# Contractions with 64 rows left, run over 128 rows with zeros in one operand, in a transformer block on one core

## The chip, the cores and the metric

The kernel runs on one core of a Trainium2 chip. The metric is the device time of one execution in microseconds, the median of a few runs. The profile is of one further execution. Engines are named as in the profile: PE is TensorE's matmul, PEld its weight load, DVE is VectorE, ACT ScalarE, POOL GpSimd and SP SyncE.

## The reference

The input x is 2 x 2048 tokens of width 576. A condition vector of width 576 for each batch entry gives six modulation vectors, and a 64 x 64 rotation.

```python
ada = silu(cond) @ w_ada + b_ada      # shift_a, scale_a, gate_a, shift_f, scale_f, gate_f
x = x + gate_a * attn(modulate(ln(x), shift_a, scale_a))        # 16 heads of width 36, w_qkv, w_proj
h = modulate(ln(x), shift_f, scale_f)
x = x + gate_f * (gelu(h @ w_fc1 + b_fc1) @ w_fc2 + b_fc2)      # hidden width 2304
U, _ = qr(P)                          # 576 x 64
R = expm(skew(silu(cond) @ W.T + b))  # 64 x 64 for each batch entry
out = x + ((x @ U) @ R - x @ U) @ U.T
```

Everything is in float32.

## The kernel before

The width 576 is four chunks of 128 features and one chunk of 64, KC = 5 chunks in all. `rows(c)` is 128 for the first four and 64 for the last. A contraction over the width is therefore a group of matmuls into one PSUM bank, of which the last has only 64 rows in both operands.

The program is a row of blocks, and no engine starts one before all have ended the one ahead: `setup` (weights, modulation, the matrix exponential), `qkv`, `attention`, `projection` and `mlp`. In the last two and in `qkv`, tokens go in 8 blocks of 512 (NBLK = 8). Every engine's instructions are written out by hand in program order, and semaphores order them between engines.

Most of the large products split each float32 operand into a high and a low part that are stored as float32r (F32R tiles), and sum three products: high with high, high with low, low with high. `split_passes` lists them. For the chunk of 64, the low part of the weight (or of w2) lies in rows 64 to 127 of the same tile as the high part, so the third product is folded into the first. Such a group has 14 matmuls: four times three of 128 rows, one of 128 rows for the last chunk, and one of 64 rows that multiplies the high weight by the low input. The 64-row one stands last:

```python
    c = KC - 1
    return passes + [(w_hi(c, P), x_hi(c, P)), (w_hi(c, rows(c)), x_lo(c, rows(c)))]
```

It is used at three places:
- `qkv`, L582: the query and key features, QKT = 9 groups (m = 0 to 8) in each block of tokens. After each group with m > 0 PE runs one step of a small elimination (L587, plain float32), which waits for a row that DVE makes (L661, L662), and at some m four or eight transposes (L561).
- `projection`, L1372: 5 groups (m = 0 to 4) in each block. Around them PE transposes the attention output, the projected rows and the normalised rows (L1334, L1387, L1394, all plain float32).
- `mlp`, L1659, `hidden(n, f)`: one of FT = 18 groups of 128 hidden features in each block n of tokens. Between two of them stands the group of L1722 (`acc`), 14 matmuls over 128 rows that add hidden group f into the output. So a stage f is: `hidden(n, f+1)`, then a piece of the work on the block before (`rear(n-1, f)`), then `acc` of f.

The pieces of `rear` are in plain float32: f = 0 a fold (L1668), f = 1 the product with the 64-wide basis (L1674, five matmuls of 128 rows), f = 3 to 7 one matmul of 64 rows each that rotates back (L1683), f = 9 to 13 four transposes each (L1692, L1698). At f = 2, 8 and 14 to 17, and in all of the first block, nothing stands between `hidden` and `acc`.

The value product in `qkv` (L571) is plain float32, not split: for each block four token tiles by two halves, 8 groups of five matmuls, the last of 64 rows. A plain float32 matmul is two records in the profile; a float32r matmul is one.

SP starts the loads of the w2 ring (L1561, three slots) as stages end. DVE and POOL fill with zeros, at the start of a block, the parts of tiles that no data covers (L1738 to L1740).

Of the kernel before, what the change touches and what calls it, by code (L numbers as in the profile page):

```python
# [11 lines left out]
P = 128  # L12
# [3 lines left out]
RD = 64  # L16
# [80 lines left out]
def setup(nc, io, g):  # L97
# [8 lines left out]
    with ExitStack() as ctx:  # L106
# [90 lines left out]
        @block.gpsimd  # L197
        def _(pool):
            pool.memset(ident[:, :], 0.0).then_inc(ident_zero, 1)
            pool.wait_ge(ident_zero, 1)  # L200
            pool.affine_select(out=ident[:, :], in_=ident[:, :], compare_op=ALU.not_equal, fill=1.0,
                               base=0, pattern=[[-1, P]], channel_multiplier=1).then_inc(ident_ready, 1)
            ch = Chain(pool, const_s)

            ch.do(pool.memset(selb[:, :, :], 0.0))
            ch.do(pool.affine_select(out=selb[:, :, :], in_=selb[:, :, :], compare_op=ALU.not_equal, fill=1.0,
                                     base=0, pattern=[[-1, B], [0, VP]], channel_multiplier=1))
            ch.do(pool.memset(M[:, :], 0.0))
            ch.do(pool.memset(X2[:, :, :], 0.0))
            pool.memset(zpad[:, :], 0.0).then_inc(mask_ready, 1)  # L210

            ch.do(pool.memset(half_mask[:, :], 1.0))
            ch.do(pool.affine_select(out=half_mask[:, :], in_=half_mask[:, :], compare_op=ALU.not_equal, fill=0.5,
                                     base=0, pattern=[[-1, RD]], channel_multiplier=1))
            ch.do(pool.affine_select(out=half_mask[:, :], in_=half_mask[:, :], compare_op=ALU.is_ge, fill=0.0,
                                     base=0, pattern=[[1, RD]], channel_multiplier=-1))

            for m in (step, stepT):
                ch.do(pool.memset(m[:, :], 0.0))
                ch.do(pool.affine_select(out=m[0:RD, 0:RD], in_=m[0:RD, 0:RD], compare_op=ALU.not_equal, fill=1.0,  # L220
                                         base=-1, pattern=[[-1, RD]], channel_multiplier=1))
            ch.do(pool.memset(step[0:1, RD - 1:RD], 1.0))
            pool.memset(one[:, :], 1.0)

            pool.wait_ge(a_in, 8 * RD)
            pool.affine_select(out=Au[:, :, :], in_=Au[:, :, :], compare_op=ALU.is_gt, fill=0.0,
                               base=0, pattern=[[0, B], [1, RD]], channel_multiplier=-1).then_inc(upper_ready, 1)
# [189 lines left out]
def qkv(nc, io, g):  # L417
# [5 lines left out]
    with ExitStack() as ctx:  # L423
# [123 lines left out]
        @block.tensor  # L547
        def _(pe):
            s.give(pe, "v_done", "tr_done", "qk_done")
            s.wait(pe, "ones_ready", 1)  # L550
            s.wait(pe, "bias_in", 32)
            for h in range(2):
                last = pe.matmul(vp[h][:, 0:HALF], ones[:, :], bvr[:, h * HALF:(h + 1) * HALF], start=True, stop=True)
            last.then_inc(s["bvb_mm"], 1)
            s.wait(pe, "bvb_ready", 2)

            def transposes(n, c):

                s.wait(pe, "xm_ready", n * KC + max(0, c - 1))
                for t in range(TPB):  # L560
                    last = pe.transpose(tp[c % 2][:, t * P:(t + 1) * P], xn[:, t, c * P:(c + 1) * P], ident[:, :])  # L561
                last.then_inc(s["tr_done"], 1)

            def iteration(it, nxt):
                s.wait(pe, "xm_ready", it * KC + KC)
                for t in range(TPB):
                    for h in range(2):

                        s.wait(pe, "v_ready", it * 2 * TPB + max(0, 2 * t + h - 1))
                        for c in range(KC):  # L570
                            last = pe.matmul(vp[h][:, 0:HALF], xm[0:rows(c), c, t * P:(t + 1) * P],  # L571
                                             wv[0:rows(c), c, h * HALF:(h + 1) * HALF], start=(c == 0), stop=(c == KC - 1))
                        last.then_inc(s["v_done"], 1)
                s.wait(pe, "xs_ready", it * KC + KC)
                for m in range(QKT):

                    s.wait(pe, "lo_ready", it * QKT + max(0, m - RING + 1))
                    cols = slice(m * P, (m + 1) * P)
                    passes = split_passes(lambda c, k: wh[0:k, c, cols], lambda c, k: wl[0:k, c, cols],
                                          lambda c, k: xh[0:k, c, :], lambda c, k: xl[0:k, c, :])  # L580
                    for n, (w, xx) in enumerate(passes):
                        last = pe.matmul(qk[m % RING][:, :], w, xx, start=(n == 0), stop=(n == len(passes) - 1))  # L582
                    last.then_inc(s["qk_done"], 1)
                    if m:

                        s.wait(pe, "row_ready", it * ELIM + m)
                        pe.matmul(el[:, 0:ML + RD], step[:, :], M[:, 0:ML + RD], start=True, stop=True).then_inc(s["elim_mm"], 1)  # L587
                    if nxt:
                        if m == min(MOD_AFTER):
                            s.wait(pe, "xn_ready", it + 2)  # L590
                        for c in MOD_AFTER.get(m, ()):
                            transposes(it + 1, c)

            s.wait(pe, "stack_in", 32)
            s.wait(pe, "xn_ready", 1)
            for c in range(KC):
                transposes(0, c)
            with pe.Fori(0, NBLK - 1) as it:
                iteration(it, True)
            iteration(NBLK - 1, False)  # L600

        @block.vector
        def _(dve):
            s.give(dve, "xs_ready", "v_ready", "lo_ready", "elim_ready")
            dve.memset(ones[:, :], 1.0).then_inc(s["ones_ready"], 1)
            dve.memset(eps[:, :], LN_EPS)
            s.wait(dve, "bvb_ready", 2)

            def stats(n, t):
# [556 lines left out]
def split_passes(w_hi, w_lo, x_hi, x_lo):  # L1166

    passes = []
    for c in range(KC - 1):  # L1170
        passes += [(w_hi(c, P), x_hi(c, P)), (w_hi(c, P), x_lo(c, P)), (w_lo(c, P), x_hi(c, P))]
    c = KC - 1
    return passes + [(w_hi(c, P), x_hi(c, P)), (w_hi(c, rows(c)), x_lo(c, rows(c)))]

def projection(nc, io, g):
# [3 lines left out]
    with ExitStack() as ctx:  # L1180
# [227 lines left out]
        def _(dve):  # L1408
            s.give(dve, "xs_ready")
            dve.memset(eps[:, :], LN_EPS)  # L1410
            dve.memset(pT[tail:P, full, :], 0.0)

            def attention_lo(it):
                for c in range(KC):
# [66 lines left out]
def mlp(nc, io, g, out):  # L1481
# [6 lines left out]
    with ExitStack() as ctx:  # L1488
# [13 lines left out]
        hh = sb("hid_hi", [P, 2, BLK], F32R)  # L1502
        hl = sb("hid_lo", [P, 2, BLK], F32R)
        xo = sb("out_tok", [P, TPB, D])
        wT = sb("rotT", [RD, BLK])
        uri = sb("URI_cur", [P, KC, RD])
        gate = sb("gate_cur", [P, KC])
        b1 = sb("b_fc1", [P, FT])
# [1 line left out]
        hp = [psum(f"hid_ps{i}", [P, BLK]) for i in range(HR)]  # L1510
        side = psum("side_ps", [P, BLK])
        names = ("copy_ready fold_done b1_in x_in x2_in h_done g_ready hh_ready hs_ready y_done x3_ready cur_ready w_done wT_ready "
                 "r_done o_ready t_done xo_ready")
        s = Counts(sem, names.split(), ("g_ready", "hs_ready", "y_done", "w_done", "xo_ready"))
        st_out = Counts(sem, ["out_st"], ["out_st"], credit=16)
        w2_in = [sem(f"w2_in{i}") for i in range(WR)]
# [81 lines left out]
        def _(act):  # L1598
# [10 lines left out]
            def rear(r, f):  # L1609

                if f == ROT_AT:
                    s.wait(act, "w_done", r + 1)
                    act.activation(wT[:, :], side[0:RD, :], ACT.Copy).then_inc(s["wT_ready"], 1)
                if f == OUT_AT:

                    st_out.wait(act, "out_st", 16 * r)
                if OUT_AT <= f < OUT_AT + full:
                    t = f - OUT_AT
                    s.wait(act, "t_done", r * KC + t + 1)
                    act.activation(xo[:, t, 0:full * P], side[:, :], ACT.Copy).then_inc(s["xo_ready"], 1)  # L1620
                if f == OUT_AT + full:
                    s.wait(act, "t_done", r * KC + KC)
                    act.activation(xo[:, :, full * P:D], side[:, :].rearrange("p (t c) -> p t c", t=TPB)[:, :, 0:tail], ACT.Copy
                                   ).then_inc(s["xo_ready"], 1)
# [19 lines left out]
        def _(pe):  # L1644
# [17 lines left out]
            def rear(r, f):  # L1662
# [13 lines left out]
                if ADD_AT <= f < ADD_AT + KC:  # L1676

                    c = f - ADD_AT
                    if c == 0:
                        s.wait(pe, "wT_ready", r + 1)  # L1680
                    else:
                        s.wait(pe, "o_ready", r * KC + c)
                    pe.matmul(side[:, :], UT[:, c * P:(c + 1) * P], wT[:, :], start=True, stop=True).then_inc(s["r_done"], 1)  # L1683
                if OUT_AT <= f < OUT_AT + full:

                    t = f - OUT_AT
# [14 lines left out]
            def stage(n, prev, nxt):  # L1701
                for f in range(FT):
# [20 lines left out]
                                             start=(f == 0 and x == 0), stop=(f == FT - 1 and x == len(passes) - 1))  # L1723
                    last.then_inc(s["y_done"], 1)

            hidden(0, 0, first=True)
            stage(0, False, True)
            with pe.Fori(0, NBLK - 2) as i:
# [6 lines left out]
        def _(dve):  # L1735
# [1 line left out]

            dve.memset(x3[tail:P, :, full, :], 0.0)  # L1738
            dve.memset(oT[tail:P, full, :], 0.0)
            dve.memset(UT[:, D:KC * P], 0.0)  # L1740

            dve.tensor_tensor(fold[:, :], ident[:, 0:RD], ident[:, RD:P], ALU.add)

# [124 lines left out]
```

## Time and profile before

| what | value |
|---|---|
| time, median of 3 runs (lowest to highest) | 4208.93 us (4204.07 to 4209.95) |
| profiled execution, its own time | 4211.17 us |
| its span, first to last instruction | 4209.4 us |
| PE busy | 4025.3 us, 96% of the span |
| DVE, ACT, POOL busy | 2086.9, 1345.9, 108.3 us |
| TensorE clock granted, mean over the span | 0.973 of full |

The profile also says what each idle stretch of an engine waited for, lists groups of instructions by source line and shape, and prints instructions in order of time. In those rows a matmul's shape is written rows*columns of its weight, for example 64*128. A matmul's length holds its way through the array, which overlaps with the next; the start-to-start distance of two neighbours says what one costs PE.

### The profile page before, as it was taken

What the parts mean: (1) busy time and instruction counts of PE and PEld (TensorE: products, weight loads), DVE (VectorE), ACT (ScalarE), POOL (GpSimd) and SP (SyncE); (2) the same over time, 40 slices, a digit from 0 to 9 for tenths busy, and PEclk for the clock granted to TensorE, in tenths of its full rate; (3) what the DMA queues carried; (4) which work ended last, traced back from release to release, by engine and by line L of the source; (5) the groups of instructions that cost most, each with busy time, mean ns of one, the idle gap of its engine ahead of it and who ended that gap; (6) DMA issues with size and microseconds to landing.
All of it is one profiled execution on the core that took longest, in us unless ns stands there. A gap on an engine that the chain in (4) does not pass through costs nothing. (4 is left out here: it accounts for less than half of the span.)

```text
span 4209.4 us, 45415 instructions
## 1 busy us (share of the span) xinstructions
PE 4025.3 (96%) x16606; PEld 2384.5 (57%) x16606; DVE 2086.9 (50%) x4269; ACT 1345.9 (32%) x1588; POOL 108.3 (3%) x113
## 2 busy tenths in 40 slices
PE   5899989999999999999999999979969999999998
PEld 2566654454444444444444444436757777777775
DVE  4444438666666666666666666615521122211221
ACT  0111112444444444444444444434410111111111
POOL 0000000000000000000000000000000000000000
PEclk8899997999999999999999999989989999999998
DMA  5232231212112121121212212035553343433332
GB/s 160 82 112 92 81 110 45 62 44 59 37 45 61 42 61 36 47 61 42 62 27 55 59 44 62 4 120 190 196 194 120 114 125 90 125 125 125 95 108 68
DMA packets 237229, 356.29 MB, mean 85 GB/s; under 512 B 117747, under 2 KB 127987, under 8 KB 223382
## 3 DMA queue, kind: packets, MB, share of 16 engines
q1 hardware_dynamic: 236814, 354.24, 28.4%
q8 instruction: 93, 1.52, 0.2%
q14 instruction: 58, 0.48, 0.0%
q10 hardware_dynamic: 264, 0.05, 0.0%
HBM read 243.50 MB, written 109.89 MB: 84 GB/s over the span
## 5 line engine op out<-in xcount | busy, mean ns | idle before, releaser
L1082 DVE TENSOR_REDUCE max_parts<-shared 128x1 f32<-128x512 f32 x2048 | 1311.1, 686 | 605.7 <-PE shared L957 600.6
L890 ACT ACTIVATE probs<-scoresT 128x1024 f32<-128x1024 f32 x1024 | 982.0, 1023 | 931.3 <-PE scoresT L936 931.3
L949 PE MATMUL av<-probs,v_stat 128*64 128x512 f32 x4096 | 949.3, 600 | 0.0
L957 PE MATMUL shared<-k_stack,q_stack 108*128 108x512 f32 x2048 | 783.5, 436 | 2.4 <-DVE basis_step L1070 1.9
L936 PE MATMUL scoresT<-q_stack,k_stack 110*128 110x512 f32 x2048 | 680.8, 414 | 8.3 <-ACT probs L890 8.3
L957 PEld LDWEIGHTS shared<-k_stack,q_stack 108*128 108x128 f32 x2048 | 392.7, 192 | 405.5 <-issue 248.3
L949 PEld LDWEIGHTS av<-probs,v_stat 128*64 128x64 f32 x4096 | 265.7, 136 | 468.5 <-issue 421.2
L1749 DVE CAST hid_hi<-hid 128x512 fp32r<-128x512 f32 x144 | 61.5, 427 | 844.4 <-ACT hid L1607 844.4
L936 PEld LDWEIGHTS scoresT<-q_stack,k_stack 110*128 110x128 f32 x2048 | 359.4, 190 | 189.3 <-ACT probs L890 132.4
L1722 PE MATMUL acc<-hid_hi,w_ring 128*128 128x512 f32 x1296 | 428.4, 402 | 1.3 <-DMA w_ring<-w_lo_scratch 1.2
L1607 ACT ACTIVATE hid<-hid_ps,b_fc 128x512 f32<-128x512 f32 x144 | 99.1, 688 | 906.7 <-PE hid_ps L1659 906.7
L1659 PE MATMUL hid_ps<-mlp_x_hi,w_hi 128*128 (+1 forms) x720 | 281.2, 391 | 26.1 <-DMA mlp_x_lo<-xs_lo_scratch 26.1
L1722 PEld LDWEIGHTS acc<-hid_hi,w_ring 128*128 128x128 f32 x1296 | 243.1, 188 | 101.4 <-issue 47.8
L1659 PE MATMUL hid_ps<-mlp_x_lo,w_hi 128*128 (+3 forms) x720 | 297.2, 413 | 0.0
L1722 PE MATMUL acc<-hid_lo,w_ring 128*128 128x512 f32 (+1 forms) x720 | 281.8, 391 | 0.0
L1659 PE MATMUL hid_ps<-mlp_x_hi,w_lo 128*128 (+1 forms) x576 | 225.3, 391 | 0.0
L571 PE MATMUL vp<-wv,x_modT 128*128 128x288 f32 (+1 forms) x640 | 180.6, 425 | 8.4 <-DVE V_all L648 7.5
L1659 PEld LDWEIGHTS hid_ps<-mlp_x_lo,w_hi 128*128 128x128 f32 (+1 forms) x720 | 135.0, 187 | 75.1 <-issue 50.7
L1659 PEld LDWEIGHTS hid_ps<-mlp_x_hi,w_hi 128*128 128x128 f32 x720 | 135.8, 189 | 62.9 <-DMA mlp_x_lo<-xs_lo_scratch 26.5
L571 PEld LDWEIGHTS vp<-wv,x_modT 128*128 128x128 f32 (+1 forms) x640 | 110.9, 188 | 75.5 <-issue 44.7
L582 PE MATMUL qk<-x_modT_lo,wqk_hi 128*128 128x512 f32 (+1 forms) x360 | 149.4, 415 | 0.0
L582 PE MATMUL qk<-x_modT_hi,wqk_hi 128*128 128x512 f32 x360 | 149.0, 414 | 0.0
(240 smaller groups left out, 2725.8 us busy)
## 6 DMA issues: line engine op xcount, KB each, us to landing
w_ring<-w_hi_scratch SPq DMA_DIRECT2D x144, 288.0 KB, 2.6
w_ring<-w_lo_scratch SPq DMA_DIRECT2D x144, 256.0 KB, 3.3
q_stack<-q_hi_scratch SPq DMA_DIRECT2D x64, 288.0 KB
k_stack<-k_hi_scratch SPq DMA_DIRECT2D x64, 288.0 KB
x_blk<-in_x SPq DMA_DIRECT2D x9, 1152.0 KB, 6.7
w_part<-in_L_cond_w_fc SPq DMA_DIRECT2D x32, 324.0 KB, 4.4
w_hi_scratch<-w_part_hi SPq DMA_DIRECT2D x32, 324.0 KB, 5.2
w_lo_scratch<-w_part_lo SPq DMA_DIRECT2D x32, 324.0 KB, 5.1
```

Of the source, the lines that this page charges most:

```text
L571: last = pe.matmul(vp[h][:, 0:HALF], xm[0:rows(c), c, t * P:(t + 1) * P], wv[0:rows(c), c, h * HALF:(h + 1) * HALF], start=(c == 0), stop= ...
L582: last = pe.matmul(qk[m % RING][:, :], w, xx, start=(n == 0), stop=(n == len(passes) - 1))
L890: act.activation(pr[i % RING][:, :], sc[i % 2][:, :], ACT.Exp, scale=SCALE).then_inc(exp_done, 1)
L936: last = pe.matmul(sc[i % 2][:, x * 512:(x + 1) * 512], k[u][0:STK + 2, m * P:(m + 1) * P], q[u][0:STK + 2, qb * QB + x * 512:qb * QB + (x ...
L949: last = pe.matmul(av[x * VW:(x + 1) * VW, :], vst[n % 2][:, m, :], pr[i % RING][:, x * 512:(x + 1) * 512], start=(m == 0), stop=(m == KT ...
L957: pe.matmul(bk[:, :], q[u][0:STK, qt * P:(qt + 1) * P], k[u][0:STK, kc * MAXW:(kc + 1) * MAXW], start=True, stop=True).then_inc(use_done, 1)
L1082: dve.tensor_reduce(mxp[:, qt, kc:kc + 1], bk[:, :], op=ALU.max, axis=AX.X).then_inc(use_free, 1)
L1607: act.activation(hb[:, f % 2, :], hp[f % HR][:, :], ACT.Gelu_apprx_tanh, bias=b1[:, f:f + 1]).then_inc(s["g_ready"], 1)
L1659: last = pe.matmul(hp[f % HR][:, :], w, xx, start=(x == 0), stop=(x == len(passes) - 1))
L1722: last = pe.matmul(acc[0:r, m, :], w2[:, f % WR, c0:c0 + r], xx[:, f % 2, :], start=(f == 0 and x == 0), stop=(f == FT - 1 and x == len(pa ...
L1749: dve.tensor_copy(hh[:, f % 2, :], hb[:, f % 2, :]).then_inc(s["hh_ready"], 1)
```

## The change

Each matmul over the last 64 features is made over 128 rows. The added 64 rows are zero in one of the two operands, so the sums stay the same.
- `split_passes` takes 128 rows of the high weight and of the low input for the last chunk. Rows 64 to 127 of the low input are set to zero once: by DVE at the start of `qkv` (x_modT_lo), of `projection` (attnT_lo) and of `mlp` (mlp_x_lo, both halves).
- The value product takes 128 rows of the input, whose upper rows hold finite data, and of the weight `wv`, whose upper rows POOL sets to zero in `setup`, ahead of the memset that releases `mask_ready`.
- In `mlp` the rotation back takes 128 rows: `rotT` gets 128 rows with zeros below, and the basis UT is copied by DVE into a new tile `UT_rows` of 128 rows with zeros. PE waits for that (`pads_ready`) before its first matmul of the block.

All other matmuls stay as they were, and PE has the same number of instructions in the same order.

```diff
@@ setup, POOL
             ch.do(pool.memset(X2[:, :, :], 0.0))
+            pool.memset(wv[rows(KC - 1):P, KC - 1, :], 0.0)
             pool.memset(zpad[:, :], 0.0).then_inc(mask_ready, 1)
@@ qkv, PE
-                            last = pe.matmul(vp[h][:, 0:HALF], xm[0:rows(c), c, t * P:(t + 1) * P],
-                                             wv[0:rows(c), c, h * HALF:(h + 1) * HALF], start=(c == 0), stop=(c == KC - 1))
+                            last = pe.matmul(vp[h][:, 0:HALF], xm[:, c, t * P:(t + 1) * P],
+                                             wv[:, c, h * HALF:(h + 1) * HALF], start=(c == 0), stop=(c == KC - 1))
@@ qkv, DVE
+            dve.memset(xl[rows(KC - 1):P, KC - 1, :].bitcast(F32), 0.0)
@@ split_passes
-    return passes + [(w_hi(c, P), x_hi(c, P)), (w_hi(c, rows(c)), x_lo(c, rows(c)))]
+    return passes + [(w_hi(c, P), x_hi(c, P)), (w_hi(c, P), x_lo(c, P))]
@@ projection, DVE
             dve.memset(pT[tail:P, full, :], 0.0)
+            dve.memset(ol[tail:P, full, :].bitcast(F32), 0.0)
@@ mlp
-        wT = sb("rotT", [RD, BLK])
+        wT = sb("rotT", [P, BLK])
+        up = sb("UT_rows", [P, KC * P])
@@ mlp, ACT
-                    act.activation(wT[:, :], side[0:RD, :], ACT.Copy).then_inc(s["wT_ready"], 1)
+                    act.activation(wT[0:RD, :], side[0:RD, :], ACT.Copy).then_inc(s["wT_ready"], 1)
@@ mlp, PE
-                    pe.matmul(side[:, :], UT[:, c * P:(c + 1) * P], wT[:, :], start=True, stop=True).then_inc(s["r_done"], 1)
+                    pe.matmul(side[:, :], up[:, c * P:(c + 1) * P], wT[:, :], start=True, stop=True).then_inc(s["r_done"], 1)
...
+            s.wait(pe, "pads_ready", 1)
             hidden(0, 0, first=True)
@@ mlp, DVE
-            dve.memset(UT[:, D:KC * P], 0.0)
+            for a in range(2):
+                dve.memset(xl[tail:P, a, full, :].bitcast(F32), 0.0)
+            dve.memset(wT[RD:P, :], 0.0)
+            dve.memset(up[RD:P, :], 0.0)
+            dve.memset(up[0:RD, D:KC * P], 0.0)
+            dve.tensor_copy(up[0:RD, 0:D], UT[:, 0:D]).then_inc(s["pads_ready"], 1)
```

The order on DVE at the start of `mlp`, before the change, up to the first split of a hidden group (tile names as in the profile: residT is `x3`, outT is `oT`):

```order
L1734 UNCONDITIONAL_BRANCH
L1738 MEMSET residT 64x2x512
L1739 MEMSET outT 64x512
L1740 MEMSET UT 64x64
L1742 TENSOR_TENSOR fold<-ident 128x64
L1749 CAST hid_hi<-hid 128x512
```

The same place on DVE in the changed program (UT_rows is `up`, rotT is `wT`):

```order
L1740 UNCONDITIONAL_BRANCH
L1744 MEMSET residT 64x2x512
L1745 MEMSET outT 64x512
L1747 MEMSET mlp_x_lo 64x512 x2
L1748 MEMSET rotT 64x512
L1749 MEMSET UT_rows 64x640
L1750 MEMSET UT_rows 64x64
L1751 COPY UT_rows<-UT 64x576
L1753 TENSOR_TENSOR fold<-ident 128x64
L1760 CAST hid_hi<-hid 128x512
```

Five memsets and one copy stand there in place of one memset of 64 x 64, and PE's first matmul of the block now waits for the copy.

## Rows read from the trace of the kernel before

**Rows 1.** qkv, projection, MLP: busy PE, PEld, DVE, ACT, POOL; clock, DMA share, GB/s
```profile
130.00:612.00 482.00, 473.67 (x1915) 324.08 (x1916) 200.03 (x550) 77.44 (x115) 0.00 (x0) 1.00 0.28 95
...
2870.00:3105.00 235.00, 190.54 (x1014) 144.12 (x1012) 120.37 (x268) 91.03 (x145) 0.71 (x3) 0.91 0.57 200
3105.00:4170.00 1065.00, 1061.70 (x4326) 773.10 (x4326) 210.06 (x365) 120.58 (x187) 4.89 (x21) 1.00 0.38 116
```

**Rows 2.** Instructions in order, MLP, hidden straight to acc: start, length (us)
```profile
3657.88 0.39 PE L1659 MATMUL hid_ps<-mlp_x_hi,w_hi 128*128 x1
3658.19 0.18 PEld L1659 LDWEIGHTS hid_ps<-mlp_x_lo,w_hi 64*128 64x128 f32 x1 [0.35 <-issue]
3658.19 0.50 PE L1659 MATMUL hid_ps<-mlp_x_lo,w_hi 64*128 x1
3658.62 0.50 PE L1722 MATMUL acc<-hid_hi,w_ring 128*128 128x512 f32 x1
3658.96 0.39 PE L1722 MATMUL acc<-hid_lo,w_ring 128*128 128x512 f32 x1
...
3661.91 0.39 PE L1659 MATMUL hid_ps<-mlp_x_hi,w_hi 128*128 x1
```

**Rows 3.** Instructions in order, MLP, a stage with the rotation back
```profile
3664.96 0.49 PE L1659 MATMUL hid_ps<-mlp_x_lo,w_hi 64*128 x1
3665.30 1.02 PE L1683 MATMUL side_ps<-rotT,UT 64*128 64x512 f32 x2
3666.24 0.50 PE L1722 MATMUL acc<-hid_hi,w_ring 128*128 128x512 f32 x1
```

**Rows 4.** Instructions in order: L1674 to L1722 in MLP; L957 to L972 in attention
```profile
3650.88 1.02 PE L1674 MATMUL side_ps<-residT,URI_cur 128*64 x2
3651.83 0.50 PE L1722 MATMUL acc<-hid_hi,w_ring 128*128 128x512 f32 x1
...
1502.15 0.40 PE L957 MATMUL shared<-k_stack,q_stack 108*128 108x512 f32 x1
1502.39 0.33 PE L972 MATMUL shared<-basis_X,basis_step 128*128 128x65 f32 x2
```

**Rows 5.** Instructions in order, MLP, a stage with transposes
```profile
3604.33 0.50 PE L1659 MATMUL hid_ps<-mlp_x_lo,w_hi 64*128 x1
3604.76 0.66 PE L1698 MATMUL side_ps<-ident,outT 128*128 128x128 f32 x4
```

**Rows 6.** Instructions in order, qkv, end of one query and key group
```profile
302.60 0.49 PE L582 MATMUL qk<-x_modT_lo,wqk_hi 64*128 64x512 f32 x1
303.02 0.49 PE L587 MATMUL elim_ps<-basis_M,basis_step 128*128 128x129 f32 x2
303.35 0.60 PE L561 MATMUL tp<-ident,x_norm 128*128 128x128 f32 x4
```

**Rows 7.** Instructions in order, qkv, the value groups of one block, neighbours merged
```profile
311.54 2.10 PE L571 MATMUL vp<-wv,x_modT 128*128 128x288 f32 x8
...
318.21 16.97 PE L571 MATMUL vp<-wv,x_modT 128*128 128x288 f32 x60 [1.07 <-DVE V_all L648]
```

**Rows 8.** Instructions in order, qkv, DVE and PE at the first elimination step
```profile
341.77 0.24 DVE L662 TENSOR_SCALAR basis_step<-basis_M,pivot 1x63 f32<-1x63 f32 x1
...
342.42 0.49 PE L587 MATMUL elim_ps<-basis_M,basis_step 128*128 128x129 f32 x2
```

**Rows 9.** Instructions in order, MLP, start of a block of tokens
```profile
3506.15 0.50 PE L1722 MATMUL acc<-hid_hi,w_ring 128*128 128x512 f32 x1 [0.22 <-DMA w_ring<-w_lo_scratch]
```

**Rows 10.** Instructions in order, projection, PE's wait in each block
```profile
2979.56 4.07 PE L1334 MATMUL trans_ps<-ident,x_resid 128*128 128x128 f32 x20 [2.07 <-DVE x_resid L1459]
```

**Rows 11.** Instructions in order, start of the program and of the MLP
```profile
3.21 4.17 PE L271 MATMUL pA<-silu_rows,sel_batch 2*126 2x288 f32 x8 [3.21 <-POOL zpad L210]
...
3092.68 0.91 DVE L1738 MEMSET residT<- 64x1024 f32 x1 [9.48 <-PEq L1180]
...
3104.89 0.80 PE L1659 MATMUL hid_ps<-mlp_x_hi,w_hi 128*128 128x512 f32 x1 [26.09 <-DMA mlp_x_lo<-xs_lo_scratch]
```

More of the change, by code:

```diff
@@ L1512, in mlp @@
         names = ("copy_ready fold_done b1_in x_in x2_in h_done g_ready hh_ready hs_ready y_done x3_ready cur_ready w_done wT_ready "
-                 "r_done o_ready t_done xo_ready")
+                 "r_done o_ready t_done xo_ready pads_ready")
         s = Counts(sem, names.split(), ("g_ready", "hs_ready", "y_done", "w_done", "xo_ready"))
```

## The prediction

> **What bounds the kernel now.** I read the busy time by stretch first [rows 1]. In the MLP PE is busy 1061.7 of 1065 us at a granted clock of 1.00, the full level of 2.4 GHz; in qkv 473.7 of 482 us, at 1.00 too; in the projection 190.5 of 235 us. So in the two long stretches time falls only if PE's own stream gets shorter. A busy PE is not a PE at its peak, though: what counts is the distance between the starts of neighbours, which I read next from the instructions in order.
>
> In a plain run of float32r matmuls that distance is 0.227 us: 13 steps lead from 3658.96 to 3661.91 [rows 2]. Around a 64-row matmul it is not. From the last 128-row one to it 0.31 us pass, from it to the next 128-row one 0.43, and one further on 0.34 (3657.88, 3658.19, 3658.62, 3658.96). 
>
> The Trainium skill has a rule for this: the page "TensorEngine Tiling (Array Packing)", section "Tiling Modes" (key properties), says that a change of tiling mode drains the TensorE. The trace agrees, by the 0.31 and 0.43 us. Another rule speaks against the change: "TensorE: Matmul & The Clock Gate", section "LDWEIGHTS", says that a weight load's time goes by its columns and not by its rows. For the load alone the trace agrees (0.18 us with 64 rows); by that rule alone the change would be worth nothing.
>
> **What it removes, stage by stage.** Does a step from float32r to plain float32, or back, cost the same drain when the rows stay alike? Back, yes: in the last L1674 pair the second starts 0.43 us behind the first, at 3651.31 (1.02 less the 0.59 of one), and L1722 follows 0.52 later, 0.09 more than 0.43, both with 128 rows [rows 4]. Forward, no: L957 (float32r, 108 rows) to L972 (plain, 128 rows) takes 0.24, the plain distance [rows 4], and L1683 follows the 64-row L1659 at 0.34 [rows 3], which is only the 0.11 that was still owed. So I take nothing for the step forward; the other bound is the full 0.20.
>
> MLP, 8 x 18 = 144 visits.
> - 60 where `acc` or another `hidden` follows: 1.08 - 0.68 = 0.40, of which I leave 0.01 for an ordinary change of group. 60 x 0.39 = 23.4 us.
> - 42 in front of the plain float32 of f = 1 and f = 9 to 13 (seven blocks): 0.09 + 0.20 for the two distances (0.43 to the transposes [rows 5]), and 0.06 behind, since four transposes take 0.66 there and 0.60 where nothing is owed [rows 5, 6]. 42 x 0.35 = 14.7.
> - 35 in front of the rotation, f = 3 to 7. From L1683 to `acc` 0.94 us pass with the pair's own 0.43 in it [rows 3], so 0.51, the same as in rows 4, where the row count does not change: that step stays, for the float32r behind it. Only the step into 64 rows goes: 35 x 0.20 = 7.0.
> - 7 at f = 0: nothing. There `acc` waits for the w2 load [rows 9], whose start goes by the end of the stage ahead, and PE would only wait longer. If it were not so: 7 x 0.39 = 2.7 more.
>
> Sum 45.1.
>
> Query and key groups, 8 x 9 = 72: 0.09 before, 0.42 - 0.23 = 0.19 after, and 0.11 on the elimination pair, whose length of 0.49 would be 0.38 (0.27 for one and a distance of 0.11, both from the transposes' 0.60) [rows 6]. 72 x 0.39 = 28.1. Two deductions in seven blocks. The first elimination (m = 1) waits for DVE's row. That is done at 342.01 and PE gets there at 342.42 [rows 8]; after the change PE comes some 0.7 us earlier (two visits, the second up to its end), while DVE's chain there hangs on the value sums ahead. PE then waits 0.3: 7 x 0.3 = 2.1. And behind the last group (m = 8) DVE splits the next input before it frees the banks of the value groups; of that visit only the earlier end of the group counts, about 0.2: 7 x 0.2 = 1.4. Left: 24.6.
>
> Value groups: eight plain matmuls take 2.10 us, so records stand 0.242 apart (2.10 less one length of 0.41, over seven). The 60 records of six groups take 16.97 where 59 x 0.242 + 0.41 = 14.69 would do [rows 7]: 2.28 too much. 0.10 of it follows the wait ahead and 0.03 is rounding, so 2.15 goes. The first two groups lie under the wait on V_all (1.07 us, which grows) and give nothing in seven blocks, up to 5.5 us if I misread it. The first block has no such wait: 7 x 0.39 + 0.20 = 2.9. Sum 7 x 2.15 + 2.9 = 18.0.
>
> Projection, 8 x 5 = 40: two of five go straight on (0.39), two run into transposes and one into a group of 64 columns (0.33 each, as above with less owed): 1.77 a block, 14.2 us. PE's wait of 2.07 us there is for DVE's sum [rows 10], and that sum takes what PE has transposed behind the same groups, so the chain shrinks with them.
>
> **What it adds.** 128 rows in place of 64 cost nothing on PE: the neighbours of 128 rows run at 0.227. DVE's memsets: 0.91 us for 64 x 1024 [rows 11], so the five memsets and the copy ahead of `pads_ready`, at most 640 wide, are an estimated 3 us, and end near 3097.5 behind the two that were there. PE starts at 3104.89, on a load [rows 11]; that wait covers them with 7 us to spare, and without it they would cost 3 us once. In qkv and projection one such memset each stands at the start, where PE waits for loads. POOL's memset of 64 x 576 stands ahead of the one that PE waits for at 3.21 [rows 11]; at DVE's price 0.5 us, and up to 1 if POOL is slower. I take 0.6, as the chain behind it sets the start of the first weights' use.
>
> **Sum.** 45.1 + 24.6 + 18.0 + 14.2 - 0.6 = 101.3 us. The profiled execution took 4211.2 (1.8 outside its span), so 4109.9; it lies 2.2 above the median of the runs shown, so **4108 us**. If none of these covers swallowed anything (2.7 + 2.1 + 1.4 + 5.5 us more), it would be 4096. Attention has no 64-row matmul in its loop (108, 110 and 128 rows) and stays.
>
> **Rivals.**
> - The step forward costs a drain after all (the other bound). Then 42 + 16 visits ahead of plain float32 keep 0.15 each, 64 eliminations 0.20, 35 rotations 0.20: 8.7 + 12.8 + 7.0 = 28.5 lost, 4136 us. For it: every forward step of float32r in these blocks now comes out of 64 rows, so none shows it alone. Against it: rows 3 and 4.
> - PE's gain outside the MLP turns into waits on DVE, as at V_all. Only 45 us stay: 4164. Against it: DVE is busy 200 of 482 us [rows 1], and in the value groups it waits for PE after the second.
> - The rows are not the cause; the 64-row matmul is also the last of its group and signals. Then nothing changes, 4209. This is what the rule on weight loads would leave. Against it: the value group's 64 rows are two records, of which only the second signals, and a group of 60 is 2.28 us too long, far more than the signals alone; attention's L957 signals each time and is followed at 0.24 [rows 4].
> - Slower: the denser stream loses clock. At the MLP's start, just after PE had idled 26 us, one matmul lasts 0.80 us in place of 0.39 [rows 11], so while the clock is low a stretch does about half its work. Against a gain of 101 us it decides once some 200 of the 1547 us of qkv and MLP ran like that. Nothing in rows 1 hints at it: 13 of 14 matmuls there already use all rows, at 1.00.
>
> **How the numbers follow.** My sum 0.86, the drain forward 0.08, DVE's waits 0.02, no change 0.02, slower 0.02. The range of 4096 to 4136 takes in the first two with their bounds, and leaves a little of each for sizes misjudged. 0.2% (8 us) is about what a measurement tells from no change: faster 0.96, same 0.02, slower 0.02.
>
> **What would show it.** After the change, 0.23 to 0.24 us between the last two matmuls of each group and the first of the next; 6.38 us for an MLP stage with nothing between in place of 6.77; no weight load that starts with its own matmul except behind plain float32; some 0.3 us of waiting at the first elimination; a longer wait on V_all and on the w2 load at f = 0. I am wrong if those distances stay above 0.3 us, or if PE's waits grow by what they shrink.

## The result and the profile after

| | before | after |
|---|---|---|
| median of 4 runs each, one chip (lowest to highest) | 4208.06 us (4204.07 to 4209.95) | 4096.11 us (4091.66 to 4098.93) |
| profiled execution, span | 4209.4 us | 4095.8 us |
| PE busy | 4025.3 us | 3900.0 us |

The ratio is 0.9731, 95% interval 0.9715 to 0.9746. On the 4208.93 us of before that the prediction started from, this is 4095.7 us: 12 us under the forecast of 4108 and 0.3 under the foot of its range. The change saved 112 us by the medians and 113.6 by the spans, where the sum had 101.3.

The three stretches of [rows 1], in the trace after (columns as there: window, length, busy time of PE, PEld, DVE, ACT, POOL, clock, DMA share, GB/s):

```profile
128.00:567.40 439.40, 424.04 (x1916) 339.73 (x1916) 199.59 (x549) 76.69 (x113) 0.00 (x0) 1.00 0.31 104
2785.00:3005.00 220.00, 202.82 (x1120) 163.82 (x1119) 116.72 (x259) 95.32 (x153) 0.00 (x0) 0.97 0.59 208
3047.00:4061.00 1014.00, 1009.92 (x4326) 786.73 (x4326) 210.21 (x366) 120.22 (x187) 4.89 (x21) 1.00 0.39 122
```

In qkv and MLP as many matmuls as in [rows 1] at the same granted clock, in less time. So PE's stream itself got shorter, as forecast. Exact ends of the stages, from the first and last matmul of each kind in the two traces (for attention, of its score matmuls):

| stage (us) | before | after | saved | sum of the prediction |
|---|---|---|---|---|
| start to first value matmul | 130.87 | 127.93 | 2.9 | -0.6 |
| qkv | 481.07 | 439.44 | 41.6 | 42.6 |
| attention | 2109.80 | 2109.96 | -0.2 | 0 |
| projection | 234.38 | 219.88 | 14.5 | 14.2 |
| MLP | 1065.26 | 1013.62 | 51.6 | 45.1 |
| behind the last `acc` | 39.27 | 35.12 | 4.2 | 0 |
| between the stages | 148.78 | 149.84 | -1.1 | 0 |

Two rows are off by more than 2 us and have a cause in the change: the MLP, and the piece behind the last `acc`. For the first row no cause in the change was found: in the ten profiles of this study that stage took 126.5 to 135.4 us, with no edit in it but the one memset. It goes with the granted clock: over the first 130 us that is 0.86 in cols128 (a stage of 126.7 us), 0.82 in before and 0.78 in tail64 (135.4).

The projection's agreement may in part be luck. Its clock of 0.91 in [rows 1] can't be set against the 0.97 here, since that window runs 41 us past the last projection matmul. Over the stage alone the clock was 0.96 before and 0.97 after, 20.4 and 14.4 us at the lower of its two levels. In all ten profiles this is 20.4 to 25.3 us where the projection's groups end in 64 rows (three profiles, stages of 234.4 to 236.8 us), and 11.4 to 14.4 us in the others (218.0 to 219.9). The sum had nothing for this. Half of the 6.0 us is an estimate of the most that came this way, 3 of the 14.5 us; no run separates the two parts.

How PE's stream reads now. MLP, `hidden` straight to `acc`, the answer to [rows 2] (start, length):

```profile
3616.45 0.39 PE L1664 MATMUL hid_ps<-mlp_x_hi,w_hi 128*128 x1
3616.45 0.19 PEld L1664 LDWEIGHTS hid_ps<-mlp_x_lo,w_hi 128*128 128x128 f32 x1
3616.67 0.39 PE L1664 MATMUL hid_ps<-mlp_x_lo,w_hi 128*128 x1
...
3616.90 0.39 PE L1727 MATMUL acc<-hid_hi,w_ring 128*128 128x512 f32 x1
...
3617.13 0.39 PE L1727 MATMUL acc<-hid_lo,w_ring 128*128 128x512 f32 x1
```

The three distances are 0.22, 0.23 and 0.23 us where they were 0.31, 0.43 and 0.34. The weights of the last product are loaded at 3616.45, one matmul ahead, and no longer together with their own matmul.

The same trace, a stage with the rotation, the answer to [rows 3]:

```profile
3580.31 0.39 PE L1664 MATMUL hid_ps<-mlp_x_lo,w_hi 128*128 x1
3580.53 1.02 PE L1688 MATMUL side_ps<-rotT,UT_rows 128*128 128x512 f32 x2
3580.99 0.80 PE L1727 MATMUL acc<-hid_hi,w_ring 128*128 128x512 f32 x1
3581.63 0.40 PE L1727 MATMUL acc<-hid_lo,w_ring 128*128 128x512 f32 x1
```

From the last `hidden` matmul to the second of `acc` 1.32 us pass. The work alone makes 0.23 + 2 x 0.43 + 0.23 = 1.32. (`acc` is shown to start at 3580.99 and to last 0.80; the profile gives part of the rotation's second pass to it. The sum over the piece is what counts.) So nothing is left of a step here, and the prediction had left 0.20.

The end of a query and key group, the answer to [rows 6] (here without transposes behind it):

```profile
288.61 0.39 PE L583 MATMUL qk<-x_modT_lo,wqk_hi 128*128 128x512 f32 x1
288.85 0.38 PE L588 MATMUL elim_ps<-basis_M,basis_step 128*128 128x129 f32 x2
288.98 0.48 PE L583 MATMUL qk<-x_modT_hi,wqk_hi 128*128 128x512 f32 x1
289.30 0.40 PE L583 MATMUL qk<-x_modT_lo,wqk_hi 128*128 128x512 f32 x1
```

The elimination pair is 0.38 long, the value that the prediction had worked out for it. From 288.61 on one sees float32r, plain float32 and float32r again in a row: 0.69 us to 289.30, and the work alone is 0.235 + 2 x 0.11 + 0.235. Here too plain float32 costs nothing at either end.

Value groups [rows 7], and the first elimination [rows 8], which now waits:

```profile
299.42 14.82 PE L572 MATMUL vp<-wv,x_modT 128*128 128x288 f32 x60 [1.85 <-DVE V_all L651]
...
320.40 0.39 PE L583 MATMUL qk<-x_modT_lo,wqk_hi 128*128 128x512 f32 x1
...
320.83 0.24 DVE L665 TENSOR_SCALAR basis_step<-basis_M,pivot 1x63 f32<-1x63 f32 x1
...
321.13 0.49 PE L588 MATMUL elim_ps<-basis_M,basis_step 128*128 128x129 f32 x2 [0.34 <-DVE basis_step L665]
```

60 records take 14.82 us (forecast 14.69, before 16.97). The row for the elimination is done at 321.07, and PE is there 0.34 us before it can start.

Some of PE's waits over the whole program (us in total, how often, longest):

```profile
PE hid_ps L1664 <- DMA mlp_x_lo<-xs_lo_scratch: 27.2, 1, 27.2
...
PE vp L572 <- DVE V_all L651: 12.9, 7, 1.9
...
PE side_ps L1673 <- DVE tail_sum L1773: 7.0, 8, 3.6
...
PE pA L272 <- POOL zpad L211: 3.8, 1, 3.8
...
PE elim_ps L588 <- DVE basis_step L665: 2.4, 7, 0.4
```

The first row covers the DVE memsets ahead of `pads_ready` as before [rows 11]. The wait on x_resid did not grow (15.7 us in both traces). V_all went from 7.5 to 12.9, as said; the elimination's 2.4 is new (forecast 2.1); PE's first matmul starts 0.6 us later behind POOL's memset (3.21 before). The fold's wait (tail_sum) went from 5.6 to 7.0. The wait on the w2 load at f = 0, which was to grow, did not: four waits of 1.2 us in all before, three of 1.0 after.

### The profile page after: what moved, and what is told of

Read it like the earlier page. It is cut to its first block and busy times, and to the rows that moved or that the text cites. A ratio compares the mean times of both kernels' runs of the same rounds, so it can differ in the third digit from the quotient of the medians.

```text
span 4095.8 us, 45423 instructions
## 1 busy us (share of the span) xinstructions
PE 3900.0 (95%) x16606; PEld 2410.6 (59%) x16606; DVE 2090.4 (51%) x4276; ACT 1344.0 (33%) x1588; POOL 108.9 (3%) x114
## 5 line engine op out<-in xcount | busy, mean ns | idle before, releaser
L952 PE MATMUL av<-probs,v_stat 128*64 128x512 f32 x4096 | 949.3, 600 | 0.0
L960 PE MATMUL shared<-k_stack,q_stack 108*128 108x512 f32 x2048 | 783.7, 436 | 2.4 <-DVE basis_step L1073 1.9
L960 PEld LDWEIGHTS shared<-k_stack,q_stack 108*128 108x128 f32 x2048 | 392.9, 192 | 405.5 <-issue 248.3
L952 PEld LDWEIGHTS av<-probs,v_stat 128*64 128x64 f32 x4096 | 265.8, 136 | 468.5 <-issue 421.2
L1664 PE MATMUL hid_ps<-mlp_x_hi,w_hi 128*128 (+1 forms) x720 | 281.2, 391 | 27.2 <-DMA mlp_x_lo<-xs_lo_scratch 27.2
L1664 PE MATMUL hid_ps<-mlp_x_lo,w_hi 128*128 (+1 forms) x720 | 281.9, 392 | 0.0
L1664 PE MATMUL hid_ps<-mlp_x_hi,w_lo 128*128 (+1 forms) x576 | 225.3, 391 | 0.0
L1664 PEld LDWEIGHTS hid_ps<-mlp_x_hi,w_hi 128*128 128x128 f32 x720 | 135.7, 189 | 63.8 <-issue 27.6
L572 PE MATMUL vp<-wv,x_modT 128*128 128x288 f32 x640 | 158.5, 407 | 13.9 <-DVE V_all L651 12.9
L1664 PEld LDWEIGHTS hid_ps<-mlp_x_lo,w_hi 128*128 128x128 f32 x720 | 135.7, 189 | 30.1
L572 PEld LDWEIGHTS vp<-wv,x_modT 128*128 128x128 f32 x640 | 120.4, 190 | 49.3 <-DVE V_all L651 16.1
L1727 PEld LDWEIGHTS acc<-hid_lo,w_ring 128*128 128x128 f32 (+1 forms) x720 | 127.6, 177 | 34.6 <-issue 8.4
```

The source lines that it names most:

```text
L572: last = pe.matmul(vp[h][:, 0:HALF], xm[:, c, t * P:(t + 1) * P], wv[:, c, h * HALF:(h + 1) * HALF], start=(c == 0), stop=(c == KC - 1))
L952: last = pe.matmul(av[x * VW:(x + 1) * VW, :], vst[n % 2][:, m, :], pr[i % RING][:, x * 512:(x + 1) * 512], start=(m == 0), stop=(m == KT ...
L960: pe.matmul(bk[:, :], q[u][0:STK, qt * P:(qt + 1) * P], k[u][0:STK, kc * MAXW:(kc + 1) * MAXW], start=True, stop=True).then_inc(use_done, 1)
L1664: last = pe.matmul(hp[f % HR][:, :], w, xx, start=(x == 0), stop=(x == len(passes) - 1))
L1727: last = pe.matmul(acc[0:r, m, :], w2[:, f % WR, c0:c0 + r], xx[:, f % 2, :], start=(f == 0 and x == 0), stop=(f == FT - 1 and x == len(pa ...
```

## The experiments

Two theories of the MLP's surplus. **Rows**: a step costs 0.20 us where the number of rows changes between 64 and more, and nothing where plain float32 meets float32r at equal rows. **Kind**: as in the prediction, a step back from plain float32 to float32r costs 0.20 as well, and the surplus comes from elsewhere. Stage times below are taken as in the table above.

### The rotation back at 64 rows (rot64)

```diff
-pe.matmul(side[:, :], up[:, c * P:(c + 1) * P], wT[:, :], ...)
+pe.matmul(side[:, :], up[0:RD, c * P:(c + 1) * P], wT[0:RD, :], ...)
```

> The changed kernel with the rotation back (f = 3 to 7) at 64 rows again, all else at 128. Row theory: PE's weight loader waits once at every change between 64 and 128 rows, 0.2 us each, and a change between float32r and plain float32 costs nothing where the weights have 128 columns. Then 35 stages get two such steps back: MLP 35 x 0.38 = 13 us longer than with the change, 1027 us in place of 1013.6. Kind theory (the prediction's): the step from plain float32 back to float32r costs 0.2 whatever the rows, so it was there all along and only the step into 64 rows comes back: 7 us, 1020.5. On the stretch after the last stage (39.3 us before, 35.1 with the change): if the 128-row rotation keeps the clock up there it is near 39 again, if the phase of the clock decides it may come out anywhere from 35 to 41.

Measured: 4119.27 us, ratio to before 0.9797 (0.9781 to 0.9814); MLP 1027.73, 14.1 more than after. A rotation stage in its trace:

```profile
3587.26 0.39 PE L1664 MATMUL hid_ps<-mlp_x_lo,w_hi 128*128 x1
3587.58 1.12 PE L1688 MATMUL side_ps<-rotT,UT_rows 64*128 64x512 f32 x2
...
3588.97 0.39 PE L1727 MATMUL acc<-hid_lo,w_ring 128*128 128x512 f32 x1
```

The same piece takes 1.71 us in place of 1.32: two steps, 0.39. 35 x 0.39 = 13.7. Rows holds, kind does not. The piece behind the last `acc` took 39.5 us again, 4.4 more than after, as expected for the case that the 128-row rotation keeps the clock up there.

### Only the rotation at 128 rows (rot128_only)

Before, with `rotT` and `UT_rows` of 128 rows and all zero fills of the change; the split groups and the value product stay at 64 rows.

```diff
 # split_passes, value product: as before
-wT = sb("rotT", [RD, BLK])
+wT = sb("rotT", [P, BLK])
+up = sb("UT_rows", [P, KC * P])
-pe.matmul(side[:, :], UT[:, c * P:(c + 1) * P], wT[:, :], ...)
+pe.matmul(side[:, :], up[:, c * P:(c + 1) * P], wT[:, :], ...)
```

> Only the rotation back at 128 rows; value, query and key, projection and hidden groups at 64 rows as before (the zero fills stay). Row theory: in those 35 stages the 64-row hidden matmul still stands between 128-row ones, so two steps remain, only one of them moves from behind the rotation to ahead of it: MLP within 1 us of before, 1065 us, total within 5 us of before. Kind theory: the step behind the rotation costs 0.2 by itself, and a step ahead of it is added: MLP 35 x 0.2 = 7 us longer than before, 1072 us.

Measured: 4207.14 us, 0.9998 (0.9988 to 1.0008); MLP 1065.38 against 1065.26. A rotation stage in its trace:

```profile
3663.99 0.50 PE L1664 MATMUL hid_ps<-mlp_x_lo,w_hi 64*128 x1
3664.42 1.12 PE L1688 MATMUL side_ps<-rotT,UT_rows 128*128 128x512 f32 x2
...
3665.61 0.40 PE L1727 MATMUL acc<-hid_lo,w_ring 128*128 128x512 f32 x1
```

The distance of 0.43 now stands ahead of the rotation, where [rows 3] has 0.34. With the 64-row `hidden` product still ahead, the way back to 128 rows only moves from behind the rotation to ahead of it. Where two 64-row pieces stand side by side, padding one of them is worth nothing; rot64 says the same for the other one, whose rotation stages take 7.66 us from `acc` to `acc` as against 7.65 before and 7.27 after. Its end behind the last `acc` is 35.2 us, as in after.

### 96 rows in place of 128 (rows96)

```diff
-return passes + [(w_hi(c, P), x_hi(c, P)), (w_hi(c, P), x_lo(c, P))]
+return passes + [(w_hi(c, P), x_hi(c, P)), (w_hi(c, 96), x_lo(c, 96))]
```

> The changed kernel with 96 rows in place of 128 in the last product of every split group (query and key, projection, hidden); value and rotation stay at 128. If what counts is whether a matmul has more than 64 rows, as the 108 and 110 rows of the attention loop suggest, all stretches are as with the change: MLP 1013.6 us, total within 5 us of it. If any row count other than 128 makes the loader wait, the 144 + 72 + 40 visits cost up to 0.4 us each again: MLP near 1065 us, total some 95 us longer than with the change.

Measured: 4098.48 us, 0.9743 (0.9727 to 0.9759); MLP 1015.36 against 1013.62.

```profile
3618.86 0.39 PE L1664 MATMUL hid_ps<-mlp_x_hi,w_hi 128*128 x1
3619.09 0.40 PE L1664 MATMUL hid_ps<-mlp_x_lo,w_hi 96*128 x1
3619.32 0.40 PE L1727 MATMUL acc<-hid_hi,w_ring 128*128 128x512 f32 x1
```

Distances of 0.23: 96 rows among 128 make no step, so it is not a change of the row count as such. Counts between 64 and 96, or under 64, were not run. The Trainium skill, page "TensorEngine Tiling (Array Packing)", section "Tiling Modes", lists 64 rows as a tiling mode (2x row tiling) beside 128 rows (no row tiling), and says that a change of mode drains the engine. The trace agrees if 96 rows count as no row tiling: 0.23 there, and 0.31 and 0.43 around 64 rows.

### The 64-column basis product widened to 128 columns (cols128)

If rows explain the rotation, what were the 0.52 us behind L1674 in [rows 4], at 128 rows on both sides? Its weights have 64 columns. This kernel is after, with 64 columns of zeros added to them.

```diff
-uri = sb("URI_cur", [P, KC, RD])
+uri = sb("URI_cur", [P, KC, P])
-last = pe.matmul(side[0:RD, :], uri[:, c, :], slot(x3, r, c, P), ...)
+last = pe.matmul(side[:, :], uri[:, c, :], slot(x3, r, c, P), ...)
+dve.memset(uri[:, :, RD:P], 0.0)
```

> The changed kernel with the product L1674 (f = 1, plain float32, weights of 64 columns) widened to 128 columns with zeros. In the changed kernel the distance from its last record to the next float32r matmul is 0.52 us, 0.09 more than its own spacing, and the next one 0.34. If plain float32 with 64 columns is itself a change that makes the loader wait, both the entry and the exit lose it here: stage f = 1 from 11.05 to about 10.7 us, 2.5 us in seven blocks. If the 0.52 is the price of plain float32 back to float32r, it stays.

Measured: 4092.90 us, 0.9740 (0.9724 to 0.9756); MLP 1012.24, 1.4 less than after. The stage f = 1, first in after, then here:

```profile
3562.91 0.39 PE L1664 MATMUL hid_ps<-mlp_x_lo,w_hi 128*128 x1
3563.22 4.50 PE L1679 MATMUL side_ps<-residT,URI_cur 128*64 x10
3567.66 0.50 PE L1727 MATMUL acc<-hid_hi,w_ring 128*128 128x512 f32 x1
3568.00 0.39 PE L1727 MATMUL acc<-hid_lo,w_ring 128*128 128x512 f32 x1
```

```profile
3557.63 0.39 PE L1664 MATMUL hid_ps<-mlp_x_lo,w_hi 128*128 x1
3557.86 4.45 PE L1679 MATMUL side_ps<-residT,URI_cur 128*128 x10
...
3562.39 0.40 PE L1727 MATMUL acc<-hid_lo,w_ring 128*128 128x512 f32 x1
```

5.09 us against 4.76: twice as wide, and 0.33 faster; the work alone is 0.23 + 10 x 0.43 + 0.23 = 4.76. So the 0.52 was the way out of plain float32 with 64 columns, and no price of plain float32. The way in, 0.31, fell to 0.23 as well. The stage f = 1 went from 11.04 to 10.72 us, 2.3 us in seven blocks, of which the stages f = 0 took back 1.0. By its time the kernel can't be told from after, since 1.4 us lie far inside the scatter of either.

### Two 64-row products in a row (twice64)

Before, with the last product of each `hidden` group done twice, so that its sum holds that low product twice.

```diff
+passes = passes + passes[-1:]   # in hidden()
```

> The kernel before with the 64-row product of every hidden group in the MLP done twice in a row (the low product of the last 64 features is added twice). If the price is one per change of row count (row theory), the second one costs only its plain distance of 0.227 us: 137 visits outside f = 0, 31 us, MLP 1096 us in place of 1065.3. If the price is one per 64-row matmul, the second costs 0.40 on top: 86 us, MLP 1151 us. On the stretch after the last stage (64-row rotation): near 39 us if that rotation decides, 35 to 41 if the phase of the clock does.

Measured, one run: 4241.76 us, MLP 1098.21, 32.95 more than before for 144 more matmuls, 0.229 each on average (0.25 in a stage with nothing between, 7.02 for 6.77; less at f = 0).

```profile
3719.69 0.39 PE L1660 MATMUL hid_ps<-mlp_x_hi,w_hi 128*128 x1
3720.01 0.73 PE L1660 MATMUL hid_ps<-mlp_x_lo,w_hi 64*128 x2
3720.66 0.50 PE L1723 MATMUL acc<-hid_hi,w_ring 128*128 128x512 f32 x1
3721.00 0.40 PE L1723 MATMUL acc<-hid_lo,w_ring 128*128 128x512 f32 x1
```

Distances of 0.32 in and 0.34 one further on, as around a single one; from the first 64-row matmul to the next of 128 rows 0.65 us pass in place of 0.43. The price is per visit among 64 rows, not per matmul: the second one costs about the 0.227 of any 512-wide float32r matmul.

### The value product at 64 rows (v64)

```diff
-last = pe.matmul(vp[h][:, 0:HALF], xm[:, c, t * P:(t + 1) * P], wv[:, c, h * HALF:(h + 1) * HALF], ...)
+last = pe.matmul(vp[h][:, 0:HALF], xm[0:rows(c), c, t * P:(t + 1) * P],
+                 wv[0:rows(c), c, h * HALF:(h + 1) * HALF], ...)
-pool.memset(wv[rows(KC - 1):P, KC - 1, :], 0.0)   # setup
```

> The changed kernel with the value product at 64 rows again, and without POOL's zero fill of its weights. Row theory: from the value product's start to the end of the last query and key group 439.4 us grow by some 2.3 in each of seven blocks and 3.2 in the first, 19.5 us, to 459; PE's wait on V_all falls from 12.9 to near 7.5 us, since the first two groups are longer again. Prediction's sizes: 18.0, 457.5. The setup ahead takes anything from 127 to 132 us as in the other runs; if POOL's fill cost its 0.6 us, PE's first matmul starts at 3.2 us again in place of 3.8.

Measured, one run: 4115.48 us; qkv 457.73, 18.3 more than after (the prediction's term: 18.0). So the query and key groups gave 41.6 - 18.3 = 23.3 (24.6). The wait on V_all fell back to 8.9 us from 12.9, which is the part of the gain in the first two groups that the wait takes, and PE's first matmul came at 3.21 us again.

### The last block's rotation alone at 64 rows (tail64)

What are the 4 us behind the last `acc`? Here the rotation of the last block runs over 64 rows and all else is after.

```diff
+kr = RD if last_block else P
-pe.matmul(side[:, :], up[:, c * P:(c + 1) * P], wT[:, :], ...)
+pe.matmul(side[:, :], up[0:kr, c * P:(c + 1) * P], wT[0:kr, :], ...)
```

> The changed kernel, in which only the rotation of the last block of tokens, after the last stage, has 64 rows (5 matmuls). So far that stretch took 39.3 and 39.5 us with 64 rows there and 35.0 to 36.0 with 128. If the rows there decide over it: near 39.4. If that was chance, by the phase of the clock: anything from 35 to 41. All else as with the change.

Measured, one run: 4106.30 us; 39.28 us behind the last `acc`. (Its stage ahead of the first value matmul took 135.4 us, the most of all, which is in the total.) Rotations and the first transposes there, in the trace before (third and fourth rotation), after, and in tail64 (the fourth):

```profile
4187.57 1.69 PE L1683 MATMUL side_ps<-rotT,UT 64*128 64x512 f32 x2 [0.79 <-DVE outT L1775]
4190.05 2.07 PE L1683 MATMUL side_ps<-rotT,UT 64*128 64x512 f32 x2 [0.79 <-DVE outT L1775]
...
4195.75 1.11 PE L1692 MATMUL side_ps<-ident,outT 128*128 128x128 f32 x4 [0.78 <-DVE outT L1775]
```

```profile
4080.13 1.12 PE L1688 MATMUL side_ps<-rotT,UT_rows 128*128 128x512 f32 x2 [0.78 <-DVE outT L1786]
...
4083.93 0.66 PE L1697 MATMUL side_ps<-ident,outT 128*128 128x128 f32 x4 [0.78 <-DVE outT L1786]
```

```profile
4085.19 2.07 PE L1689 MATMUL side_ps<-rotT,UT_rows 64*128 64x512 f32 x2 [0.78 <-DVE outT L1787]
...
4090.89 1.11 PE L1698 MATMUL side_ps<-ident,outT 128*128 128x128 f32 x4 [0.78 <-DVE outT L1787]
```

The waits are alike (0.78 to 0.79); the same work takes 2.07 against 1.12 us and 1.11 against 0.66. The first two of the five rotations take 1.12 us in all three traces. The clock around the fourth rotation, before and after:

```profile
4188.00:4194.00 6.00, 4.43 (x6) 0.99 (x4) 1.38 (x2) 0.00 (x0) 0.00 (x0) 0.50 0.00 0
```

```profile
4077.00:4084.00 7.00, 3.88 (x9) 0.96 (x8) 2.75 (x4) 0.00 (x0) 0.00 (x0) 1.00 0.00 0
```

At the program's end PE works one piece at a time and waits between. In all ten profiles a first stretch at the lower clock lies over the fold and the basis product, and the rotations begin at 1.00, the level of 2.4 GHz. With 64-row rotations the granted clock falls to 0.50 again, the lower level of 1.2 GHz, by the third of them and stays there to the end. With 128-row ones it stays at 1.00 through all five and falls only among the transposes behind them. This second fall comes 16.9 to 17.8 us behind the last `acc` in the four profiles with 64 rows, 26.5 to 29.5 us in the six with 128. By length too, ten profiles fall in two groups: 39.27, 39.53, 39.47 and 39.28 us with 64 rows (before, rot64, twice64, tail64), 35.01 to 35.99 with 128 (the six others). That the rows of the rotation decide is shown; by which way they keep the clock up is not.

### Fewer steps in attention (groups4)

Attention's `av` matmuls (L952) have 64-column weights, and L952 to L960 takes 0.52 us. This kernel is cols128 with 8 runs of `av` a head in place of 10, each of four slots, and one more slot in the ring (the tables of the schedule follow).

```diff
-RING = 7
-GROUPS = (3, 3, 3, 3, 4) * NQB
+RING = 8
+GROUPS = (4, 4, 4, 4) * NQB
```

> The changed kernel with L1674 at 128 columns, and in the attention the weighted sums (L949, plain float32, weights of 64 columns) in 8 runs of 4 slots for each head in place of 10 runs of 3 or 4; one more buffer for the probabilities. If entering and leaving plain float32 with 64 columns costs 0.2 us each, as L1674 showed, 64 runs fewer save 64 x 0.4 = 26 us: attention loop 2084 us in place of 2110, total near 4068. If they cost nothing, or ScalarE's exponentials no longer hide behind longer runs, it stays at 2110 or grows.

Measured: 4106.65 us, 0.9760 (0.9743 to 0.9778); attention 2116.94 us, 7.9 more than in cols128. The distances between the starts of neighbours, summed over one head (from 20 heads of each trace):

| us per head | cols128 | groups4 |
|---|---|---|
| into a piece that writes `shared`, from another such piece (L960, L970, L975 behind L960 or L975) | 7.11 | 9.10 |
| all others, the steps at `av` among them | 59.23 | 57.53 |
| sum | 66.34 | 66.63 |

With two runs less, two distances of each head pass from the second row to the first (30 there in place of 28), 0.47 us of bare work. Without them the steps that went are worth 1.2 us a head, and 1.5 came back, so the 26 us that were expected did not come. On what they were lost, the weight loads say, in cols128 and then here (busy, mean ns | idle before, by what ended it):

```profile
L960 PEld LDWEIGHTS shared<-k_stack,q_stack 108*128 108x128 f32 x2048 | 392.7, 192 | 406.1 <-issue 248.3 <-DVE max_parts L1085 82.7 <-DVE basis_step L1073 2.1
...
L975 PEld LDWEIGHTS shared<-basis_X,basis_step 128*128 128x128 f32 x128 | 24.0, 189 | 7.6 <-issue 1.6
```

```profile
L960 PEld LDWEIGHTS shared<-k_stack,q_stack 108*128 108x128 f32 x2048 | 392.2, 192 | 384.5 <-issue 198.0 <-DVE max_parts L1085 111.8 <-DVE basis_step L1073 2.1
...
L975 PEld LDWEIGHTS shared<-basis_X,basis_step 128*128 128x128 f32 x128 | 19.0, 188 | 25.1 <-DVE max_parts L1085 22.6 <-issue 2.4
```

The loads ahead of the pieces that write the banks of `shared` wait 29 + 23 us more for max_parts, DVE's reduction that empties them. These 52 us are about the 1.5 us of 32 heads (48 us), so the gain went into that wait. That PE fills these banks faster than DVE reads them, in the longer stretches between the runs of `av`, is the likely reading and was not tested, and no other grouping was tried.

## Why the prediction fell short

**What was right.** The mechanism, and its place in PE's stream: steps into and out of 64 rows, with the weight load that can't run ahead. The 0.40 us per visit holds (0.39 to 0.40 for the direct stages: 6.77 us to 6.37). So do the value term (18.0, measured 18.3), the projection by its size (14.2, 14.5, perhaps in part by the clock), the query and key groups within 1.3 us (24.6, 23.3; 0.3 of that is the longer elimination wait, the rest was not traced), the covers over the memsets, the growing wait on V_all, and POOL's 0.6 at the start. The rivals fell: no forward drain at 128 columns (0.22 from L1664 to L1688), waits on DVE grew by some 9 us in all, where the second one needed 56, no fall of the clock in the long stages, and no slower time.

**The step that failed** is the one on the 35 rotations: "that step stays, for the float32r behind it". It took the 0.52 us behind L1674 [rows 4] for the price of plain float32 before float32r, since both sides have 128 rows. That row had a second peculiarity, its 64 columns, and cols128 shows that these were the cause. The 0.51 behind the rotation [rows 3] was the step out of 64 rows, and it went with the rows. Measured from `acc` to `acc`, the 35 stages lost 13.1 us together in place of 7.0. That is 6.1 of the 6.5 us by which the MLP was missed. Of the rest, f = 0 gave 1.4 us in its seven stages, where nothing was counted because the wait on the w2 load would grow, which it did not. Against that f = 1 gave 1.4 in place of 2.5 (11.25 to 11.04 us a stage): the step into its 64-column product stayed (0.31 to L1679), so for that product the step forward did cost. The direct stages with the first block (23.4, as forecast) and the transposes (12.3, forecast 12.3) came out as counted. rot64 shows the same from the other side, 14.1 us for giving the 64-row rotation back, and rot128_only shows that the rotation's own rows are worth nothing while `hidden` ends in 64 rows.

**The term that was missing** is the end of the program, 4.2 us. The sum treated everything behind the last `acc` as unchanged. It has the same rotation in it, and tail64 shows that its 128 rows bring the time there, by the clock (0.64 of full over that piece before, 0.81 after). [rows 1] ends at 4170, and the sum never went past that.

The rest of the difference, 2.9 us ahead of the first value matmul in this pair of profiles, is no effect of the change that any run could show; it lies inside the scatter of that stage. So the measured time lies near 4096, the foot of the range, for other reasons than the one given there: the elimination swallowed its share (2.4 us), and the wait on V_all grew by 5.4.

## What to carry to other kernels

In a dense stream of matmuls count the visits to 64 rows (or to plain float32 with 64 columns), not the matmuls in them: a visit among others of more than 64 rows cost about 0.4 us here, whether it was one matmul long or two, and zeros up to 96 or 128 rows take it away. Pieces of 64 rows that stand side by side are padded together or not at all. Before a price is taken from a single row, list everything in which that row differs from its neighbours, and look for a second one that differs in one thing only; and give the piece behind the last long stage a row of its own. Where PE waits between small pieces, look at the clock before and after: at the program's end it decided the gain.

## What the runs showed of the hardware

- At 128 columns and equal rows, changing between float32r and plain float32 cost nothing, either way (1.32 us around the rotation, 0.69 around an elimination, both the bare work).
- Plain float32 with 64 columns cost 0.33 us a visit between float32r matmuls of 128 columns (5.09 against 4.76 us). A float32r matmul with 64 columns did not: the last `acc` group of low parts in after goes on after 0.24.

```profile
3559.71 0.40 PE L1727 MATMUL acc<-hid_lo,w_ring 128*64 128x512 f32 x1
3559.95 0.39 PE L1664 MATMUL hid_ps<-mlp_x_hi,w_hi 128*128 x1
```

- In the thin end of the program the granted clock fell to 0.50 by the third of five 64-row rotations, and with 128-row ones only among the transposes behind them, at the same instructions and like waits (0.78 to 0.79 us).
